# A Mamba and mixture-of-experts block: wider products, a new gate chain, other places, and an earlier first LayerNorm

### What is the reference?

```python
xn = layernorm(x)
# Mamba branch
h = xn @ fc1_w.T + fc1_b
xc, z = split(h @ in_proj_w.T)                  # 512 + 512
u = silu(causal_conv4(xc) + conv_b)
dt_low, Bm, Cm = split(u @ x_proj_w.T)          # 16, 16, 16
dt = softplus(dt_low @ dt_proj_w.T + dt_proj_b)
hstate[t] = exp(dt[t] * A) * hstate[t-1] + dt[t] * u[t] * Bm[t]   # 512 x 16 states
y[t] = sum over states of hstate[t] * Cm[t]
mamba = ((y + u * D) * silu(z)) @ out_proj_w.T @ fc2_w.T + fc2_b
# mixture of experts: 8 experts, the two best
g = softmax(xn @ Wg + bg);  top-2 of g, normalised to sum 1
moe = sum over the two of gate * (xn @ We[e] + be[e])
out = x + mamba + moe
```

### What does the change do?

A product of C now covers both channel blocks of a unit, 1024 columns in one instruction, in 3 slots of 1024 where there were 5 of 512, and TURN_LAG grows by one step. The gate chain keeps the logits and the masked logits in PSUM, compares with per-partition scalars for each of the four token blocks, and takes its bias in ScalarE's copy (Q_LINK counts half steps); one sum of it moves to GpSimd. The norm loses two small GpSimd operations. Nearly all Q_ constants, several banks and the delays between a job and its taker get other values. The first LayerNorm runs before the wait for the weights; in_proj and fc1 get a semaphore of their own and are loaded first, and the split of the expert weights is waited for later.

```diff
-TURN_LAG = (7, 7, 6, 6) + (5,) * 28
+TURN_LAG = (8, 8, 7, 7) + (6,) * 28
-PROD_SLOTS = 5
+PROD_SLOTS = 3
...
-Q_MOE = ((2, 3), (4, 5), (12, 13), (23, 24), (29, 30), (41, 42), ...
+Q_MOE = ((1, 3), (5, 6), (12, 13), (23, 25), (28, 29), (40, 41), ...
...
-Q_TOP2 = tuple(range(32, 45))
-Q_E2 = 48
-Q_SHARE = (50, 51, 52, 53, 54, 55)
+Q_LINK = (60, 66, 67, 68, 70, 71, 72, 75, 90, 91, 92, 94, 102)
+Q_GATE_POOL = 47
+Q_E2 = 44
...
-        prod = sb("prod", [P, PROD_SLOTS, CT])
+        prod = sb("prod", [P, PROD_SLOTS, HK, CT])
...
             def load_c(ck, m):
-                wait(sp, prod_ready, ck.count(STEPS, HK * (unit_before(C_SLOT, m) + 1)))
+                wait(sp, prod_ready, ck.count(UNITS, unit_before(C_SLOT, m) + 1))
...
             load_x(Chunk(0, 0))
+            for dst, src in in_loads:
+                sp.dma_start(dst, src).then_inc(w_in_loaded, 16)
...
-            def multiply_c(ck, i):
+            def multiply_c(ck, m):
-                m, kk = i // HK, i % HK
-                pool.wait_ge(scan_done, ck.count(STEPS, i + 1))
-                if kk == 0:
-                    pool.wait_ge(c_loaded[C_SLOT[m]], ...)
-                wait(pool, prod_turned, ck.count(STEPS, unit_before(PROD_SLOT, i) + 1))
-                pool.tensor_tensor(prod[:, PROD_SLOT[i], :], h[:, m % H_SLOTS, kk, :], c_wide[:, C_SLOT[m], :],
-                                   ALU.mult).then_inc(prod_ready, 1)
+                pool.wait_ge(scan_done, ck.count(STEPS, HK * (m + 1)))
+                pool.wait_ge(c_loaded[C_SLOT[m]], ...)
+                wait(pool, prod_turned, ck.count(STEPS, HK * (unit_before(PROD_SLOT, m) + 1)))
+                pool.tensor_tensor(prod[:, PROD_SLOT[m], :, :], h[:, m % H_SLOTS, :, :],
+                                   c_wide[:, C_SLOT[m], :].unsqueeze(1).to_broadcast([P, HK, CT]), ALU.mult).then_inc(prod_ready, 1)
...
+            def join_gates(f):
+                pool.wait_ge(gate_chain, f.count(N_GATE, N_GATE - 1))
+                pool.tensor_tensor(gw[:, 0, :, :], gw[:, 2, :, :], gw[:, 3, :, :], ALU.add).then_inc(gate_chain, 1)
...
-                    lambda: dve.tensor_tensor(lg, logits, b_gate[:], ALU.add),
-                    lambda: dve.tensor_reduce(gs[:, 0, :], lg, AX_X, ALU.max),
-                    lambda: dve.tensor_tensor(eq, lg, wide_of(0), ALU.is_equal),
...
-                    lambda: dve.tensor_scalar(gs[:, 5, :], gs[:, 4, :], 1.0, None, ALU.add),
...
+                lg = bank[:, 0:TB * NE].rearrange("p (t e) -> p t e", t=TB)
+                l2 = bank[:, TB * NE:2 * TB * NE].rearrange("p (t e) -> p t e", t=TB)
+                    dve.tensor_reduce(best, lg, AX_X, ALU.max).then_inc(gate_chain, 1)
+                    for t in range(TB):
+                        dve.scalar_tensor_tensor(r1[:, t, :], lg[:, t, :], best[:, t:t + 1], prio[:, 0, :],
+                                                 ALU.is_equal, ALU.mult).then_inc(gate_chain, 1)
+                    dve.tensor_reduce(first1, r1, AX_X, ALU.max).then_inc(gate_chain, 1)
+                    for t in range(TB):
+                        dve.tensor_scalar(k2[:, t, :], r1[:, t, :], first1[:, t:t + 1], -BIG,
+                                          ALU.is_equal, ALU.mult).then_inc(gate_chain, 1)
+                    dve.tensor_tensor(l2, lg, k2, ALU.add).then_inc(gate_chain, 1)
...
+                    for t in range(TB):
+                        dve.tensor_scalar(gates[:, f.part, t, 0:NE], r1[:, t, :], share[:, t:t + 1], 1.0,
+                                          ALU.mult, ALU.mult).then_inc(gates_set, 1)
...
-            dve.wait_ge(w_loaded, 16 * N_LOADS)
+            first_norm()
...
-            pe.wait_ge(w_loaded, 16 * N_LOADS)
-            pe.wait_ge(consts_set, N_CONSTS)
+            pe.wait_ge(w_in_loaded, 16 * 2)
+            pe.wait_ge(consts_set, N_MEMSETS + 1)
             for i, (fill, _, _) in enumerate(prep_jobs):
+                if i == XD_AT:
+                    pe.wait_ge(w_loaded, 16 * N_LOADS)
...
+            def front_and_experts():
+                first_front()
+                pe.wait_ge(exp_split, 2 * KT)
```

More of the change, by code:

```diff
@@ L38 @@
 H_SLOTS = 4
-Q_XNT = ((0,), (1,))
-Q_YG = ((3,), (6,), (12,), (15,))
+Q_XNT = ((0,), (2,))
+Q_YG = ((4,), (6,), (11,), (14,))
 Q_GT = (21,)
[L43 to L53, removed]
+Q_XC = ((7, 8), (14, 15), (17, 19), (20, 22))
+Q_Z = ((6, 7), (9, 10), (19, 20), (22, 24))
+Q_LOGIT = (16, 17)
+Q_LOGIT_TURN = (24,)
+Q_OUT = ((26, 27), (34, 37), (35, 38), (44, 45))
+Q_XD = (29, 30, 31, 33)
+Q_BC = (41,)
+Q_DT = ((41,), (42,), (49,), (52,))
+Q_DUT = ((53,), (57,))
+Q_DUT_LATE = ((0,), (10,))
+Q_MOE = ((1, 3), (5, 6), (12, 13), (23, 25), (28, 29), (40, 41), (46, 48), (47, 48, 49), (49, 50), (50, 51), (54, 55), (55, 56, 57), (57, 58), (58, 59, 60), (59, 60, 61), (61, 62))
 Q_ACC = (39, 7)
-Q_GATE_Y = (4, 7, 13, 16)
-Q_EDGE = (17, 18, 19, 20, 21)
-Q_EDGE_ADD = 25
+Q_GATE_Y = (5, 6, 15, 16)
+Q_EDGE = (19, 20, 21, 22, 23)
+Q_EDGE_ADD = 24
 Q_SILU = 29
-Q_TOP2 = tuple(range(32, 45))
-Q_E2 = 48
-Q_SHARE = (50, 51, 52, 53, 54, 55)
[L63 to L66, removed]
+Q_LINK = (60, 66, 67, 68, 70, 71, 72, 75, 90, 91, 92, 94, 102)
+Q_GATE_POOL = 47
+Q_E2 = 44
+Q_STATS = (25, 27, 29, 29)
+Q_AGGR = 29
+Q_RSTD = 30
+Q_NORM = 30
+TAKE_XN, SPLIT_XN, TAKE_XC, FIRST_TAP, LAST_TAPS, TAKE_Z = 2, 2, 2, 1, 3, 3
+TAKE_LOGIT, TAKE_XD, SPLIT_XD, TAKE_BC, TAKE_DT, TAKE_DUT, TAKE_GT = 2, 3, 2, 1, 4, 1, 2
+CLAMP, LN, MAX, TIMES_U = 2, 6, 6, 8
+TAKE_YG, TAKE_OUT, TAKE_MOE = 1, 1, 1
+Q_LOAD_X, Q_STORE_C, Q_LOAD_RES = 18, 56, 48
 XNT, LOGIT, LOGIT_TURN, XC, XDBL, BC, DELTA, DUT = "xnT", "logit", "logit_turn", "xc", "xd", "bc", "dt", "duT"
@@ L146, in mamba_moe_kernel @@
     HIST = TAPS - 1
-    G0 = 64
+    BT0, L0 = 64, 96
     BC0 = 32
@@ L200, in mamba_moe_kernel @@
         small = sb("small", [P, CT])
-        logitT = small[0:NE, :]
-        bcT = small[BC0:BC0 + 2 * NSTATE, :]
-        gT = small[G0:G0 + NE + 1, :]
+        gT = [small[at:at + NE + 1, 0:CT // 2] for at in (0, 32)]
+        b_out = [small[at:at + NE + 1, CT // 2:CT] for at in (0, 32)]
+        bcT = small[BT0:BT0 + 2 * NSTATE, :]
+        logitT = small[L0:L0 + NE, :]
         xdR = sb("xdR", [P, CT], F32R)
@@ L243, in mamba_moe_kernel @@
         passed = sem("passed")
+        w_in_loaded = sem("w_in_loaded")
         w_loaded = sem("w_loaded")
+        w_exp_loaded = sem("w_exp_loaded")
+        gate_split = sem("gate_split")
+        exp_split = sem("exp_split")
         consts_set = sem("consts_set")
@@ L358, in join_out @@
             return fill, w_out[:, a, :], lambda bank: bank[:, 0:DM]
[L360 to L365, removed]
+        JOIN_AT = 2 * KT
+        XD_AT = JOIN_AT + 2 * KT
+        DT_AT = XD_AT + 2
+        BIAS_AT = DT_AT + 1
+        FC2_AT = BIAS_AT + 1
+        SPLIT_JOBS = [JOIN_AT + i for i in range(2 * KT)] + [DT_AT]
+        prep_jobs = ([turn_in(m, half) for m in range(KT) for half in range(2)]
+                     + [join_in(i, half) for i in range(KT) for half in range(2)]
                      + [(turn_xd, w_xd[:, :, 0:XR], lambda bank: bank[:, 0:DT * XR].rearrange("p (a x) -> p a x", a=DT)),
@@ L368, in mamba_moe_kernel @@
                         (turn_dt, w_dt[0:XR, :], lambda bank: bank[0:XR, :])]
-                     + [join_in(i, half) for i in range(KT) for half in range(2)]
-                     + [(join_bias, b_xz[:], lambda bank: bank[:, 0:ET])] + [join_out(a) for a in range(DT)])
+                     + [(join_bias, b_xz[:], lambda bank: bank[:, 0:ET])] + [turn_fc2(m) for m in range(KT)]
+                     + [join_out(a) for a in range(DT)])
         block = ctx.enter_context(nc.Block())
@@ L377, in mamba_moe_kernel @@
         N_EDGE = len(Q_EDGE) + 1
-        N_NORM = 4 + TB
-        N_GATE = len(Q_TOP2) + len(Q_SHARE)
+        N_NORM = 2 + TB
+        N_GATE, N_TOP2, GATE_BANK = 28, 12, 16
+        N_GT = 2
         def moe_added_at(ck, i, j):
@@ L441, in unit_before @@
             return at
-        PROD_SLOT = [i % PROD_SLOTS for i in range(STEPS)]
+        PROD_SLOT = [m % PROD_SLOTS for m in range(UNITS)]
         X_SLOT = [q % X_BANKS for q in range(STEPS)]
@@ L481, in behind_last @@
                 steps(ck, has_front=False, has_norm=False, has_steps=False)
-            return before_first, behind_last
+            return first_norm, first_front, behind_last
         @block.sync
         def _(sp):
-            loads = [
+            in_loads = [
                 (s_inp, in_proj_w.rearrange("(e p) m -> p e m", p=P)),
                 (s_fc1, fc1_w.rearrange("(m p) i -> p m i", p=P)),
+            ]
+            loads = [
                 (s_fc2, fc2_w.rearrange("(o p) m -> p o m", p=P)),
@@ L503, in _ @@
                 (s_gate, Wg.rearrange("(k p) e -> p k e", p=P)),
-                (b_out[0:NE, :], be),
-                (b_out[NE:NE + 1, :], fc2_b.rearrange("(a n) -> a n", a=1)),
-            ]
[L507 to L510, removed]
+            ]
```

(179 more changed lines are left out.)

145 lines of the change are left out of this document (51 added, 94 removed).

### What does the profiler show before the change?

One profiled execution on the slowest core, in us unless ns is written; L12 is line 12 of the kernel. 1 busy time (PEld: TensorE's weight loads), 2 busy tenths in 40 slices (PEclk: granted clock), 3 DMA queues, 4 the chain that ended last, 5 costly groups with the idle time before them and its releaser, 6 DMA issues.

```text
span 4030.0 us, 92878 instructions
## 1 busy us (share of the span) xinstructions
PE 3707.4 (92%) x24616; PEld 3072.4 (76%) x24616; DVE 3691.7 (92%) x4936; ACT 3305.2 (82%) x6297; POOL 3657.7 (91%) x4442
## 2 busy tenths in 40 slices
PE   4899999999999999999999999999999999999998
PEld 2777777777777777777777777777777777777777
DVE  2999999999999999999999999999999999999996
ACT  2988888888888887888878888888888888888885
POOL 1899999999999999999999999998999999999997
PEclk8999999999999999999999999999999999999999
DMA  2222222222222222223222222222222222222222
GB/s 68 74 80 84 86 86 80 87 78 86 84 82 87 79 84 83 87 79 88 80 83 85 83 85 81 81 86 84 80 88 79 86 84 85 82 83 81 80 83 66
DMA packets 210661, 331.03 MB, mean 82 GB/s; under 512 B 25449, under 2 KB 78194, under 8 KB 210082
## 3 DMA queue, kind: packets, MB, share of 16 engines
q1 hardware_dynamic: 210082, 324.37, 26.2%
HBM read 306.46 MB, written 17.83 MB: 80 GB/s over the span
## 4 chain that ended last, share of the span: by engine, by line
PE 58%; issue 15%; POOL 11%; DVE 10%; ACT 3%; DVEq 1%; POOLq 0%; SPq 0%; DMA 0%; ACTq 0%
PE ps_j L1108 26%; PE ps_x L1226 16%; PE ps_a L1237 13%; POOL prod L681 6%; DVE h L1050 5%; POOL xb L695 2%; PE ps_j L1197 2%; DVE u L978 1%; POOL wide L666 1%; DVE xnT L996 1%; DVE acc L1038 1%; POOL dt L659 1%; ACT dA L857 1%; ACT xb L834 1%; POOL state L704 1%
## 5 line engine op out<-in xcount | busy, mean ns | idle before, releaser
L681 POOL TENSOR_TENSOR prod<-h,c_wide 128x512 f32<-128x512 f32 x2048 | 2638.6, 1293 | 249.6 <-DVE h L1050 164.0
L1050 DVE TENSOR_TENSOR_SCAN h<-dA,state,ps_x 128x512 f32<-128x512 f32 x2048 | 2586.5, 1270 | 232.8 <-PE ps_x L1226 148.7
L857 ACT ACTIVATE dA<-dt,A 128x512 f32<-128x512 f32 x2048 | 1468.0, 717 | 146.8 <-DVE h L1050 126.3
L834 ACT ACTIVATE xb<-duT,bc 128x256 f32<-128x256 f32 x3072 | 1431.5, 499 | 110.6 <-PE ps_x L1226 108.9
L1226 PE MATMUL ps_x<-ident,xb 128*128 128x128 f32 x8192 | 1255.8, 276 | 161.8 <-DVE h L1050 72.9
L1226 PEld LDWEIGHTS ps_x<-ident,xb 128*128 128x128 f32 x8192 | 975.8, 141 | 549.1 <-issue 194.5
L1237 PE MATMUL ps_a<-ident,prod 128*128 128x128 f32 x8192 | 1210.2, 273 | 25.3 <-ACT yT L847 24.6
L1237 PEld LDWEIGHTS ps_a<-ident,prod 128*128 128x128 f32 x8192 | 954.8, 141 | 32.0 <-issue 31.2
L1108 PE MATMUL ps_j<-w_exp,xnT 128*128 128x512 f32 x3072 | 924.1, 417 | 0.8 <-ACT duT L820 0.8
L1108 PEld LDWEIGHTS ps_j<-w_exp,xnT 128*128 128x128 f32 x3072 | 520.6, 190 | 67.6 <-ACT duT L820 1.1
L1108 PE MATMUL ps_j<-xnT,w_xz 128*128 128x512 f32 x1536 | 482.8, 423 | 22.7 <-DVE xnT L996 20.3
(11 more groups left out here) (125 smaller groups left out, 2533.0 us busy)
## 6 DMA issues: line engine op xcount, KB each, us to landing
c_wide<-c_rows SPq DMA_DIRECT2D x1024, 256.0 KB, 3.1
xin<-in_L_attn_x_dram SPq DMA_DIRECT2D x32, 512.0 KB, 4.8
acc<-in_L_attn_x_dram SPq DMA_DIRECT2D x32, 512.0 KB, 4.2
out_dram<-acc SPq DMA_DIRECT2D x128, 128.0 KB, 1.7
h<-in_L_attn_in_proj_w_dram SPq DMA_DIRECT2D x1, 1024.0 KB
dt<-in_L_ffn_We_dram SPq DMA_DIRECT2D x1, 1024.0 KB
u<-in_L_ffn_We_dram SPq DMA_DIRECT2D x1, 1024.0 KB
c_rows<-small SPq DMA_DIRECT2D x32, 32.0 KB, 2.6
```

The lines of the kernel that those rows point to most:

```text
L681: pool.tensor_tensor(prod[:, PROD_SLOT[i], :], h[:, m % H_SLOTS, kk, :], c_wide[:, C_SLOT[m], :], ALU.mult).then_inc(prod_ready, 1)
L834: act.activation(xb[:, XB_SLOT[m], t, :], duT[:, t, half * HD:(half + 1) * HD], ACT.Identity, scale=bc[:, ck.part, t, n:n + 1]).then_inc(x ...
L857: act.activation(dA[:, q % DT, :], dt[:, ck.part, k, :], ACT.Exp, scale=A[:, k, n:n + 1]).then_inc(dA_ready, 1)
L1050: dve.tensor_tensor_scan(h[:, m % H_SLOTS, kk, :], dA[:, q % DT, :], ps_x[X_SLOT[q]][:], state[:, slot_before(ck), n, k:k + 1], ALU.mult, ...
```

### How fast was the old version?

| what | value |
|---|---|
| median of 3 runs | 4026.58 us |
| profiled execution, time / span | 4031.79 / 4030.0 us |
| mean granted TensorE clock | 0.992 of full speed |
| busy: PE / PEld / DVE / ACT / POOL | 3707.4 / 3072.4 / 3691.7 / 3305.2 / 3657.7 us |
| chain that ended last | PE 58%, issue 15%, POOL 11%, DVE 10%, ACT 3% |
| scan (L1050), 2048 of them | 1270 ns each |
| gate chain on DVE, lines L940 to L959, summed | 267.8 us, 19 operations a chunk |

### Faster or slower?

Run time went up by 2.4%.

The changed kernel takes 4126.43 us (median of 4 runs, 4112.53 to 4135.43) against 4026.74 us before: ratio 1.0245, 95% interval 1.0211 to 1.0278. It is slower by about 100 us. The profiled execution spans 4131.2 us.

The account below looks back on a forecast made before the run. No engine alone was taken as the bound: TensorE, VectorE and GpSimd pass work round a ring, each waiting 6 to 7%. 4027 − 45 (steady part) − 17 (start) = 3965 us, range 3885 to 4040.

Parts of the forecast that it names:

- One wide product takes 2.37 us where two took 2.59: On GpSimd, one 1024-wide product of C replaces two 512-wide ones; over 1024 units 225 us less, 5.6% of the span.
- The gate chain costs 5 to 10 us a chunk: On VectorE, the new chain was taken at 6 us a chunk against 8.4 for the old, saving 75 us.
- VectorE's small operations may wait longer behind the longer GpSimd instruction: On VectorE, a way to end slower: 2 us a chunk more, about 4075 us; chance of slower 0.18.
- the product comes too late to TensorE: Other way to end slower: the wide product, started only after the second scan, reaches TensorE late; about 4075 us, slower 0.18.
- TensorE's own load stays: On TensorE in the steady part, busy 935 of 1000 us was taken as the floor, about 240 us below.
- a fifth of that comes back: With GpSimd relaxed and VectorE a little, a fifth of TensorE's gap to its floor returns, 45 us.
- The start gives about 17 us: At the start, taking the wait for all loads, the w_exp split and the LayerNorm off the chain gives about 17 us.
- The norm, put at nothing: GpSimd's norm in the steady part: the prediction gave it no term in its sum.

### Why was the prediction wrong?

The main cause of the slowdown: the 17 small scalar operations a chunk that the new gate chain runs within SBUF on VectorE wait for the GpSimd instruction in progress, and the 1024-wide product made that instruction 2383 ns long where it was 1293. With the product split in two halves again and nothing else changed the kernel took 3963 us instead of 4126; with the operations replaced by reductions that only copy and do not wait, 3842 us (part of that gain is work left out); and with both, 3907 us, so without the waits the wide product is a gain of 65 us. A second cause, smaller and apart from it, is the longer norm on GpSimd, worth 60 us.

- *One wide product takes 2.37 us where two took 2.59, 225 us less of GpSimd's time.* Nearly right for the product: 2383 ns, and the group fell from 2638.6 to 2439.8 us, by 199. GpSimd as a whole lost only 75 us, as its norm grew by 84.
- *The gate chain costs 5 to 10 us a chunk, taken as 6, a saving of 75 us.* This is the step that failed. It took 389 us, 12.2 us a chunk: 121 us more than before, not 75 less. The prediction took 486 ns, the mean of a 4-column scalar operation, for the price of the operation, set 150 ns beside it, and chose near the lower with no row for the choice. The 486 ns were a price and a wait: 145 ns where nothing stood in its way, up to 936 behind a 512-wide product; behind a 1024-wide one the same form took 1839 ns on average, 170 at the least. The two parts of the change were priced one by one, and much of the cost lies in their meeting: splitting the product alone took 163 us off.
- *VectorE's small operations may wait longer behind the longer GpSimd instruction: 2 us a chunk, 4075 us.* The mechanism was named as the way to lose, but sized at half: the chain grew by 3.8 us a chunk, and the kernel took 4126. The other half of that sentence, that the product comes too late to TensorE, is refuted: in the changed kernel TensorE was idle 2.1 us in all before the transposes of the product.
- *TensorE's own load stays, the floor is about 240 us below, and a fifth of that comes back.* (65 of 1000 us over the whole run are about 260, a small slip.) The load did not stay: 3707 to 3802 us of busy time for the same 24616 matmuls. Behind the late VectorE it idled about 4 us once a chunk, the granted clock fell to 0.50 (1.2 GHz) in the slice after, and four transposes took 1.06 us instead of 0.60. With the 17 operations replaced by reductions it was back at 3703 us.
- *The start gives about 17 us.* Right in kind, and more: the first scan began at 82.9 us instead of 107.0, 24 us earlier.
- *The norm, put at nothing.* It loses two small operations, and this hid a loss: as subtract and multiply the GpSimd operation takes 1218 ns, as multiply and add 558. With multiply and add in its place (not the reference's norm), and nothing else changed, the kernel took 4066 us, 60 us less.
- Moving the late links of the chain to other steps did not help (4165 us), but that edit brought 73 us of a new wait for GpSimd's sum with it, so it does not clear the places. The other new places were not tried one by one; what each is worth stays open.

### What carries over to other kernels?

Before making a GpSimd instruction longer, list the VectorE instructions that run beside it wholly within SBUF, and look which forms wait. Here tensor_scalar did, and in the kernel before tensor_tensor: each can wait for nearly the whole of the GpSimd instruction (2059 ns of 2383, 1122 of 1293), and so can everything behind it in VectorE's list. Reductions (154 ns) and reciprocals (163 ns) within SBUF did not. For a small operation look at minimum, median and maximum, not the mean: a spread from 170 to 2059 ns over the same 4 columns is a wait that the profile counts as busy time. An engine at 92% busy may thus be full of waits: VectorE's share was 92% with these waits, at 4126 us, and 92% without them, at 3842 us.

### What did the runs show of the hardware?

- On GpSimd, a scalar operation of subtract then multiply over 128x256 float32 takes 1218 ns, multiply then add 558 to 562 ns.
- In the kernel before, VectorE's tensor_tensor over 128x32 with both inputs in SBUF took 167 to 1122 ns beside 512-wide GpSimd products.
- Splitting a 128x1024 product on GpSimd into two of 512 costs about 200 ns (2383 against 2 x 1291).
- VectorE's scalar_tensor_tensor with its first input in PSUM (128x8) took 214 to 220 ns on average beside the same GpSimd load, 227 at the most, so with no sign of a wait; the tensor_scalar groups within SBUF took 378 to 1839 on average.
- One idle of 3.94 us on TensorE was followed by a granted clock of 0.50 and 0.69 in the slices of 4 us from 2068 and 2072 us. The Trainium skill, in the page "TensorE: Matmul & The Clock Gate", section "What's actually happening", gives the two levels as 1.2 and 2.4 GHz; the slice at 0.50 agrees with the lower.
